# Two-layer graph network on one core: the last batch item's residual, layer norm and stores spread over three engines

## The chip, the cores and the metric

The kernel runs on one core of a Trainium2 chip. The metric is the time of one execution on the device, in microseconds (us), as the median of the runs. Inputs and outputs lie in HBM.

## The reference

There are 8 batch items with 1024 nodes and 256 features each. Each goes through two graph layers, each with a residual and a layer norm around it:

```python
x = layernorm(x + L0(x, adj))      # x1
x = layernorm(x + L1(x, adj))      # out

# L0: e = leaky_relu(sj + si + ab); alpha = adj * exp(e); transition = alpha / rowsum(alpha)
#     H = X Wk0 + (T X) Wk1 + (T T X) Wk2 + biases; relu(H)
# L1: q, k = split(x @ W_qk.T); v = x @ W_v.T
#     w = sum(q @ k.T / 8 * adj, axis=-1)          one number per node
#     w = softmax(w, axis over the 1024 nodes)     p
#     return w * v
```

What matters here is the very last piece: for each node the output row is layernorm(x1 + p * v), where p is one number per node and becomes known only when all scores of the batch item are done.

## The kernel before

The batch items go through a software pipeline of three stages: front (first-layer projections, adjacency weighting), back (the two hops, x1, q, k, v and scores) and tail (softmax p, y2 = x1 + p*v, its layer norm, the store). `slot(s, front, back, tail)` on each engine does the front of item s, the back of item s-1 and the tail of item s-2. The slots run in the order 0, 1, a hardware loop over 2 to 7, then slot 8 with back and tail only, and slot 9 with the tail alone. In slots 2 to 8 the tail is woven into other work. In slot 9 nothing else is left, and this is the part that the change touches. Work is held in node tiles: a batch item has 8 tiles of 128 nodes by 256 features (NT = 8), in two halves of 4 (TPH = 4). Each engine has its own program in its own order; semaphores tie them together.

The order of slot 9 is written out by hand. On VectorE (line 801 on) it takes the maximum of the scores, gets the sum back from TensorE, and writes p_col (L806, L808). Then for it = 3 to 6 it makes two tiles of y2 (`y2_tile`, L789: xn = v_sb * p_col + xn) and their statistics (`y2_stats`, L794). After every four tiles comes `moments` (four aggregations L758, n_mean L760, var_e L761). For each half GpSimd then makes rstd by a power (L409) and shift (L411) in `norm_scale`. ScalarE normalises tiles 0 to 3 after the first half's shift and tiles 4 and 5 after the second's (`normalise_out`, L522: v_sb = xn * rstd + shift). VectorE normalises tiles 6 and 7 (`normalise_last`, L766). SyncE stores four pairs of tiles, 256 KB each, in the order of the tiles (L337), each when its two tiles are done. It then waits for all four stores (L375), and the program ends.

v is in v_sb because ScalarE copied it there in slot 8 from the PSUM banks in which TensorE left it (L560). The banks of v tiles 5, 6 and 7 are not written again before the end. In `v_bank(False, j)` the banks of tiles 4 to 7 are gen[2], gen[0], gen[1], gen[2]: tile 7 takes the bank of tile 4.

Of the kernel before, what the change touches and what calls it, by code (L numbers as in the profile page):

```python
# [6 lines left out]
P = 128  # L7
F32 = mybir.dt.float32
F32R = mybir.dt.float32r
ALU = mybir.AluOpType  # L10
ACT = mybir.ActivationFunctionType
# [7 lines left out]
def bass_gnn_pair(nc, xT, x, adj, adjT, Wv, bv, aw, ab, Wk, bk, WqkT, WvT, out):  # L19
# [32 lines left out]
    with ExitStack() as ctx:  # L52
# [108 lines left out]
        s_out = [sem(f"s_out{i}") for i in range(NH)]  # L161
        s_last = sem("s_last")
        last_dve = sem("last_dve")

        s_const = sem("s_const")
        s_id0 = sem("s_id0")
# [106 lines left out]
        @block.sync  # L273
        def _(sp):
            def load_xt(f, c):
                if has_prior(f - 1):

                    sp.wait_ge(w_part_done, nth(f - 2, SU, SU - SR + c + 1))
                elif f == 1:

                    sp.wait_ge(xt_lo_done, nth(f - 1, XC, c + 1))
                sp.dma_start(stage[:, c, :].rearrange("p (c n) -> p c n", c=DC),
                             xT[f].rearrange("(c p) n -> p c n", p=P)[:, :, c * XCW:(c + 1) * XCW])\
                    .then_inc(s_xt[c], 16)

            def load_adj_a(f, u):

                if u >= MR:
                    sp.wait_ge(a_lo_done, nth(f, UNITS, u - MR + 1))
                elif has_prior(f):  # L290
                    sp.wait_ge(a_lo_done, nth(f - 1, UNITS, (u + MR if u + MR < UNITS else u) + 1))
                h, jt = divmod(u, NT)
                sp.dma_start(m_unit[:, u % MR, :],
                             adjT[f].rearrange("(j p) i -> p j i", p=P)[:, jt, h * HALF:(h + 1) * HALF])\
                    .then_inc(s_adja[u], 16)

            def load_adj_s(g, front, v):

                if v >= SR:
                    sp.wait_ge(w_part_done, nth(g, SU, v - SR + 1))  # L300
                elif front and v < XC:
                    sp.wait_ge(xt_lo_done, nth(g + 1, XC, v + 1))
                elif has_prior(g):
                    sp.wait_ge(w_part_done, nth(g - 1, SU, SU - SR + v + 1))
                h, it = divmod(v, NT)
                sp.dma_start(stage[:, v % SR, :],
                             adj[g].rearrange("(n p) j -> p n j", p=P)[:, it, h * HALF:(h + 1) * HALF])\
                    .then_inc(s_adjs[v % SR], 16)

            def load_weights(group, sem_):  # L310
                for dst, src in group:
                    sp.dma_start(dst, src.rearrange("(c p) n -> p c n", p=P)).then_inc(sem_, 16)


            load_weights(((wv_nat, Wv),), s_par_u)
            sp.dma_start(aw_row, aw.rearrange("a o -> o a").to_broadcast([P, 2 * D])).then_inc(s_par_u, 16)

            def slot(s, front, back, tail):
                f, g, t = s, s - 1, s - 2
                if front:  # L320
                    for c in range(XC):
                        load_xt(f, c)
                    if not has_prior(f):
                        load_weights(((w10_raw[:, :, 0:D], Wk[1]), (w10_raw[:, :, D:2 * D], Wk[0])), s_par_w10)
                    for u in range(XC):
                        load_adj_a(f, u)
                if back:
                    for v in range(XC):
                        load_adj_s(g, front, v)
                if not front and not back:  # L330
                    for i in range(TPH):
                        if i < 3:
                            sp.wait_ge(out_done, nth(t, NT, 2 * i + 2))
                        else:
                            sp.wait_ge(last_dve, 2)
                        pair = slice(2 * i, 2 * i + 2)
                        sp.dma_start(out[t].rearrange("(n p) d -> p n d", p=P)[:, pair, :], v_sb[:, pair, :])\  # L337
                            .then_inc(s_last, 16)
                    return
                for h in range(NH):  # L340
                    tiles = slice(h * TPH, (h + 1) * TPH)
                    if tail:

                        sp.wait_ge(out_done, nth(t, NT, (h + 1) * TPH))
                        sp.dma_start(out[t].rearrange("(n p) d -> p n d", p=P)[:, tiles, :],
                                     v_sb[:, tiles, :]).then_inc(s_out[h], 16)
                    if back:
                        if not tail:
                            sp.wait_ge(s_w2_ready, 1)
                            sp.wait_ge(s_bias, 2)  # L350
                        sp.dma_start(xn[:, tiles, :],
                                     x[g].rearrange("(n p) d -> p n d", p=P)[:, tiles, :]).then_inc(s_xn[h], 16)
                    if front and h == 0:
                        load_adj_a(f, XC)
                if front:
                    for u in range(XC + 1, MR):
                        load_adj_a(f, u)
                    if not has_prior(f):
                        load_weights(((wqk_raw, WqkT), (wvT_raw, WvT)), s_par_rest)
                        sp.dma_start(bk_rows, bk.rearrange("(o k) d -> o (k d)", o=1).to_broadcast([P, K * D]))\  # L360
                            .then_inc(s_par_rest, 16)
                if back:
                    for v in range(XC, SR):
                        load_adj_s(g, front, v)
                if front:
                    for u in range(MR, UNITS):
                        load_adj_a(f, u)
                if back:
                    for v in range(SR, SU):
                        load_adj_s(g, front, v)  # L370

            run_slots(sp, slot)
            for h in range(NH):
                sp.wait_ge(s_out[h], nth(B - 2, 16, 16))
            sp.wait_ge(s_last, 16 * TPH)  # L375

        @block.gpsimd
        def _(pool):
# [26 lines left out]
            def norm_scale(b, h, var, rs, sh):  # L405
# [4 lines left out]
                pool.wait_ge(rs, nth(b, 2, h + 1))  # L410
                TT(shift[:, half], n_mean[:, half], rstd[:, half], ALU.mult).then_inc(sh, 1)  # L411

            def bias_sum():
                pool.wait_ge(s_par_rest, N_REST * 16)
                TT(bias_row[:, :], bk_rows[:, 0:D], bk_rows[:, D:2 * D], ALU.add).then_inc(s_bias, 1)
                pool.wait_ge(s_bias, 1)
                TT(bias_row[:, :], bias_row[:, :], bk_rows[:, 2 * D:3 * D], ALU.add).then_inc(s_bias, 1)
                pool.wait_ge(s_bias, 2)
# [8 lines left out]
            def slot(s, front, back, tail):  # L427
# [10 lines left out]
                for it in range(NT):  # L438
                    if back:
                        pool.wait_ge(z_hi_done, nth(g, NT, it + 1))  # L440
                        TT(z_cat[:, it, D:2 * D], xw[:, it, 0:D], z_cat[:, it, 0:D].bitcast(F32), ALU.subtract)\  # L441
                            .then_inc(z_lo_done, 1)
                    if tail and it in (4, 6):
                        norm_scale(t, it // 2 - 2, var2_done, rstd2_done, shift2_done)
                if back and not tail:
                    weights_qkv_lo()
                if front:
# [36 lines left out]
        def _(act):  # L484
# [34 lines left out]
            def normalise_out(t, n):  # L519
                if n % TPH == 0:  # L520
                    act.wait_ge(shift2_done, nth(t, 2, n // TPH + 1))
                nc.scalar.activation(v_sb[:, n, :], xn[:, n, :], ACT.Identity, bias=shift[:, n:n + 1],  # L522
                                     scale=rstd[:, n:n + 1]).then_inc(out_done, 1)

            def xw_copy(f, g, back, nt):
                if back:
                    act.wait_ge(res_done, nth(g, NT, nt + 1))
# [34 lines left out]
            def slot(s, front, back, tail):  # L562
# [9 lines left out]
                for it in range(NT):  # L572
# [5 lines left out]
                    if tail and it == 1:  # L578
                        act.wait_ge(nmax_done, nth(t, 1, 1))
                        nc.scalar.activation(e_col[:, :], w_col[:, :], ACT.Exp, bias=n_max[:, :], scale=SCALE,  # L580
                                             accum_out=e_sum[:, :]).then_inc(p_exp_done, 1)
                    if tail and it == 5:
                        for n in range(TPH):
                            normalise_out(t, n)
                if front and not back:
                    w10_hi_copy()
                if front:
                    for nt in range(NT):
                        y_hi_tile(f, nt)
                    g_hi_columns(f)  # L590
                if tail:
                    normalise_out(t, TPH)
                    normalise_out(t, TPH + 1)
                    if back:
                        normalise_out(t, NT - 2)
                if front and not back:
                    for u in range(UNITS):
                        a_hi_unit(f, g, back, u)
# [58 lines left out]
        def _(dve):  # L657
# [102 lines left out]
                V.tensor_scalar(n_mean[:, half], mv[:, half, 0], -1.0, None, ALU.mult)  # L760
                V.tensor_tensor(var_e[:, half], mv[:, half, 1], var_e[:, half], ALU.add).then_inc(var, 1)  # L761

            def normalise_last(t):
                dve.wait_ge(shift2_done, nth(t, 2, 2))
                for n in (NT - 2, NT - 1):
                    V.tensor_scalar(v_sb[:, n, :], xn[:, n, :], rstd[:, n:n + 1], shift[:, n:n + 1],  # L766
                                    ALU.mult, ALU.add).then_inc(last_dve, 1)

# [31 lines left out]
            def slot(s, front, back, tail):  # L800
                f, g, t = s, s - 1, s - 2

                for it in range(NT):
                    if tail and it == 3:
# [2 lines left out]
                        dve.wait_ge(tinv_done, nth(t, 1, 1))  # L807
                        V.tensor_scalar(p_col[:, :], e_col[:, :], t_inv[:, :], None, ALU.mult).then_inc(p_done, 1)  # L808
                        dve.wait_ge(p_done, nth(t, 1, 1))
                    y2_step = tail and 3 <= it < 7  # L810
                    z_step = back and (tail or it >= 2)
                    if z_step:
                        row_sum(g, it)
# [51 lines left out]
                        row_inverse(f, it)  # L865
                        z_tile(f, it)
                if not front and not back:
                    normalise_last(t)
                if not back:
                    return  # L870

# [336 lines left out]
```

## Time and profile before

| what | value |
|---|---|
| median of 3 runs | 707.9 us (707.8 to 710.19) |
| profiled execution, its own time | 710.3 us |
| profiled execution, span from first to last instruction | 708.4 us |
| mean granted TensorE clock | 0.983 |
| busy: PE, DVE, ACT, POOL | 670.7, 449.0, 350.1, 386.3 us |
| bytes moved by DMA | 94.87 MB |

PE is TensorE, DVE VectorE, ACT ScalarE, POOL GpSimd, SP SyncE; a q behind the name is that engine's sequencer (SPq issues the stores). Times of the timeline count from the start of the span. A row of the timeline shows the start, the duration (for several instructions run together, from the first start to the last end), engine, line, operation, output and inputs, and the number of instructions. Instructions of one engine overlap a little: the start of the next lies before the end of the one ahead, so the pace is shorter than the duration. "Landing" is the time from the issue of a DMA to its last byte being reported.

### The profile page before, as it was taken

How to read it: one execution, taken by the hardware profiler on the slowest of the kernel's cores; microseconds unless marked ns; L12 is line 12 of the kernel's file. 1: busy time of each engine (PE TensorE's matmuls, PEld its weight loads, DVE VectorE, ACT ScalarE, POOL GpSimd, SP SyncE). 2: the span in 40 equal slices, each digit the busy share in tenths (PEclk: the TensorE clock that was granted, in tenths of full speed). 3: DMA queues.
4: the chain of work that ended last, by engine and by line, in shares of the span. 5: the costliest groups of instructions: out<-in, count | busy, mean ns of one | idle time of the engine just before them, and what ended most of it. 6: DMA issues, size and time to landing. Idle time of an engine off the chain costs nothing.

```text
span 708.4 us, 14848 instructions
## 1 busy us (share of the span) xinstructions
PE 670.7 (95%) x4852; PEld 630.9 (89%) x4852; DVE 449.0 (63%) x1361; ACT 350.1 (49%) x827; POOL 386.3 (55%) x436
## 2 busy tenths in 40 slices
PE   4999999999999999999999999999999999999880
PEld 4889988999889998999889998999989998899870
DVE  6733677467566676476765775666764766654466
ACT  3663276263852468343762638524683437613422
POOL 4399288535783267732884347842677328823301
PEclk9899999999999999999999999999999999999995
DMA  8344414427171541726144271725517261405031
GB/s 288 108 133 159 153 61 147 151 76 252 50 246 53 161 175 59 238 74 220 61 143 153 74 247 49 235 65 155 180 60 237 74 222 59 145 34 178 1 120 59
DMA packets 64731, 94.87 MB, mean 134 GB/s; under 512 B 5440, under 2 KB 31680, under 8 KB 64704
## 3 DMA queue, kind: packets, MB, share of 16 engines
q1 hardware_dynamic: 64144, 94.13, 40.3%
q10 hardware_dynamic: 560, 0.39, 0.2%
q8 instruction: 15, 0.25, 0.1%
q14 instruction: 12, 0.10, 0.0%
HBM read 86.11 MB, written 8.39 MB: 133 GB/s over the span
## 4 chain that ended last, share of the span: by engine, by line
PE 82%; DVE 7%; DMA 3%; ACT 3%; issue 3%; POOL 0%; ACTq 0%; DVEq 0%; POOLq 0%; SPq 0%
PE hop L917 9%; PE hop L919 9%; PE hop L918 9%; PE hop L980 8%; PE hop L981 8%; PE hop L982 8%; PE gen L917 5%; PE gen L919 5%; PE gen L918 5%; DMA stage<-adj_dram 2%; DVE stage L749 2%; PE hop L1029 2%; PE misc L917 2%; PE misc L919 2%; PE misc L918 2%
## 5 line engine op out<-in xcount | busy, mean ns | idle before, releaser
L393 POOL TENSOR_TENSOR a_lo<-m_unit,a_hi 128x512 fp32r<-128x512 f32 x128 | 163.8, 1298 | 36.0 <-ACT a_hi L517 24.9
L917 PE MATMUL hop<-z_cat,a_hi 128*128 128x256 f32 x512 | 144.8, 283 | 0.0
L919 PE MATMUL hop<-z_cat,a_lo 128*128 128x256 f32 x512 | 144.1, 281 | 0.0
L918 PE MATMUL hop<-z_cat,a_hi 128*128 128x256 f32 x512 | 144.0, 281 | 0.0
L980 PE MATMUL hop<-y_cat,a_hi 128*128 128x258 f32 x480 | 136.5, 284 | 3.2 <-DVE stage L749 1.7
L981 PE MATMUL hop<-y_cat,a_hi 128*128 128x258 f32 x480 | 136.0, 283 | 0.0
L982 PE MATMUL hop<-y_cat,a_lo 128*128 128x258 f32 x480 | 134.3, 280 | 0.0
L455 POOL TENSOR_TENSOR xn<-xw,xn 128x256 f32<-128x256 f32 x64 | 47.3, 739 | 96.8 <-ACT xw L607 96.8
L918 PEld LDWEIGHTS hop<-z_cat,a_hi 128*128 128x128 f32 x512 | 96.4, 188 | 0.0
L917 PEld LDWEIGHTS hop<-z_cat,a_hi 128*128 128x128 f32 x512 | 96.4, 188 | 0.0
L919 PEld LDWEIGHTS hop<-z_cat,a_lo 128*128 128x128 f32 x512 | 96.4, 188 | 0.0
L980 PEld LDWEIGHTS hop<-y_cat,a_hi 128*128 128x128 f32 x480 | 90.1, 188 | 4.5 <-DVE stage L749 2.6
L718 DVE SCALAR_TENSOR_TENSOR m_unit<-si_b,factor,m_unit 128x512 f32<-128x512 f32 x128 | 90.1, 740 | 5.2 <-DMA m_unit<-adjT_dram 4.9
L982 PEld LDWEIGHTS hop<-y_cat,a_lo 128*128 128x128 f32 x480 | 91.4, 190 | 0.0
L981 PEld LDWEIGHTS hop<-y_cat,a_hi 128*128 128x128 f32 x480 | 90.6, 189 | 0.0
L577 ACT CAST z_cat<-xw 128x256 fp32r<-128x256 f32 x64 | 26.1, 407 | 130.6 <-DVE xw L784 130.6
L441 POOL TENSOR_TENSOR z_cat<-xw,z_cat 128x256 fp32r<-128x256 f32 x64 | 46.8, 740 | 80.0 <-ACT z_cat L577 79.0
L607 ACT ACTIVATE xw<-xw 128x256 f32<-128x256 f32 x64 | 26.7, 417 | 114.2 <-DVE xw L850 114.2
L917 PE MATMUL gen<-w_hi,xt_hi 128*128 128x512 f32 (+1 forms) x208 | 74.0, 356 | 7.8 <-DVE w_lo L697 7.8
L517 ACT CAST a_hi<-m_unit 128x512 fp32r<-128x512 f32 x128 | 79.5, 634 | 1.1 <-DVE m_unit L718 1.1
L919 PE MATMUL gen<-w_hi,xt_lo 128*128 128x512 f32 (+1 forms) x208 | 71.8, 345 | 0.0
L918 PE MATMUL gen<-w_lo,xt_hi 128*128 128x512 f32 (+1 forms) x208 | 71.8, 345 | 0.0
(174 smaller groups left out, 1502.5 us busy)
## 6 DMA issues: line engine op xcount, KB each, us to landing
m_unit<-adjT_dram SPq DMA_DIRECT2D x128, 256.0 KB, 5.2
stage<-adj_dram SPq DMA_DIRECT2D x128, 256.0 KB, 4.0
stage<-xT_dram SPq DMA_DIRECT2D x32, 256.0 KB, 5.3
xn<-x_dram SPq DMA_DIRECT2D x16, 512.0 KB, 4.6
out_dram<-v_sb SPq DMA_DIRECT2D x14, 512.0 KB, 3.3
out_dram<-v_sb SPq DMA_DIRECT2D x4, 256.0 KB, 2.1
xw<-Wk_dram SPq DMA_DIRECT2D x2, 256.0 KB, 7.0
xn<-bk_dram SPq DMA_DIRECT2D x1, 384.0 KB, 9.1
```

Of the source, the lines that this page charges most:

```text
L393: TT(a_lo[:, jt, cols], m_unit[:, u % MR, :], a_hi[:, jt, cols].bitcast(F32), ALU.subtract)\
L441: TT(z_cat[:, it, D:2 * D], xw[:, it, 0:D], z_cat[:, it, 0:D].bitcast(F32), ALU.subtract)\
L455: TT(xn[:, it, :], xw[:, it, D:2 * D], xn[:, it, :], ALU.add).then_inc(res_done, 1)
L517: nc.scalar.copy(a_hi[:, jt, h * HALF:(h + 1) * HALF], m_unit[:, u % MR, :]).then_inc(a_hi_act, 1)
L607: nc.scalar.activation(xw[:, it, D:2 * D], xw[:, it, D:2 * D], ACT.Relu).then_inc(relu_done, 1)
L718: V.scalar_tensor_tensor(m_unit[:, u % MR, :], si_b[h][:, :], factor[:, jt, 0:1], m_unit[:, u % MR, :], ALU.max, ALU.mult).then_inc(m_done, 1)
L917: mm(o, l_hi, r_hi, start=first, stop=False)
L918: mm(o, l_hi, r_lo, start=False, stop=False)
L919: return mm(o, l_lo, r_hi, start=False, stop=last)
L980: mm(o[:, 0:YL], a_hi[:, jt, rows], y_cat[:, jt, 0:YL], start=(jt == 0), stop=False)
L981: mm(o[:, 0:YL], a_hi[:, jt, rows], y_cat[:, jt, YL:2 * YL], start=False, stop=False)
L982: last = mm(o[:, 0:YL], a_lo[:, jt, rows], y_cat[:, jt, 0:YL], start=False, stop=(jt == NT - 1))
```

## The change

All of it is in slot 9 (tail alone). Slots 0 to 8 keep their instructions.

- ScalarE multiplies v tiles 0 to 3 by p, in place in v_sb. GpSimd adds x1, one tile after the other, each when ScalarE's product is there.
- VectorE makes y2 of tiles 4 to 7 (tile 4 from v_sb, tiles 5 to 7 from PSUM), then the statistics and moments of tiles 4 to 7, then the statistics and moments of tiles 0 to 3.
- GpSimd makes rstd and shift of tiles 4 to 7 first, then those of tiles 0 to 3, behind its four additions.
- ScalarE normalises tiles 4 to 7, then 0 and 1, in place of tiles 0 to 3, then 4 and 5. VectorE normalises tiles 2 and 3.
- SyncE stores the pairs (4,5), (6,7) and (2,3); ScalarE issues the store of pair (0,1) after a wait for its own results.

```diff
@@ SyncE
-                    for i in range(TPH):
-                        if i < 3:
-                            sp.wait_ge(out_done, nth(t, NT, 2 * i + 2))
-                        else:
-                            sp.wait_ge(last_dve, 2)
-                        pair = slice(2 * i, 2 * i + 2)
-                        sp.dma_start(out[t].rearrange("(n p) d -> p n d", p=P)[:, pair, :], v_sb[:, pair, :])\
-                            .then_inc(s_last, 16)
+                    rows = out[t].rearrange("(n p) d -> p n d", p=P)
+                    for i in (2, 3):
+                        sp.wait_ge(out_done, nth(t, NT, 2 * i - 2))
+                        sp.dma_start(rows[:, 2 * i:2 * i + 2, :], v_sb[:, 2 * i:2 * i + 2, :]).then_inc(s_last, 16)
+                    sp.wait_ge(last_dve, 2)
+                    sp.dma_start(rows[:, 2:4, :], v_sb[:, 2:4, :]).then_inc(s_last, 16)
                     return
@@ GpSimd
+            def last_scale(t, h, k):
+
+                half = slice(TPH * h, TPH * h + TPH)
+                pool.wait_ge(var2_done, nth(t, 2, k))
+                TT(rstd[:, half], var_e[:, half], neg_half[:, :], ALU.pow).then_inc(rstd2_done, 1)
+                pool.wait_ge(rstd2_done, nth(t, 2, k))
+                TT(shift[:, half], n_mean[:, half], rstd[:, half], ALU.mult).then_inc(shift2_done, 1)
...
-                    if tail and it in (4, 6):
+                    if back and tail and it in (4, 6):
                         norm_scale(t, it // 2 - 2, var2_done, rstd2_done, shift2_done)
+                if tail and not back:
+                    for n in range(TPH):
+                        pool.wait_ge(pv_last, n + 1)
+                        TT(xn[:, n, :], v_sb[:, n, :], xn[:, n, :], ALU.add).then_inc(y2_pool, 1)
+                    last_scale(t, 1, 1)
+                    last_scale(t, 0, 2)
@@ ScalarE
+            def last_rows(t):
+
+                act.wait_ge(p_done, nth(t, 1, 1))
+                for n in range(TPH):
+                    nc.scalar.mul(v_sb[:, n, :], v_sb[:, n, :], p_col[:, n:n + 1]).then_inc(pv_last, 1)
+                for k, tiles in ((1, range(TPH, NT)), (2, range(2))):
+                    act.wait_ge(shift2_done, nth(t, 2, k))
+                    for n in tiles:
+                        nc.scalar.activation(v_sb[:, n, :], xn[:, n, :], ACT.Identity, bias=shift[:, n:n + 1],
+                                             scale=rstd[:, n:n + 1]).then_inc(out_done, 1)
+                act.wait_ge(out_done, nth(t, NT, TPH + 2))
+                act.dma_start(out[t].rearrange("(n p) d -> p n d", p=P)[:, 0:2, :], v_sb[:, 0:2, :])\
+                    .then_inc(s_last, 16)
...
-                    if tail and it == 5:
+                    if back and tail and it == 5:
                         for n in range(TPH):
                             normalise_out(t, n)
...
-                if tail:
-                    normalise_out(t, TPH)
-                    normalise_out(t, TPH + 1)
-                    if back:
-                        normalise_out(t, NT - 2)
+                if tail and not back:
+                    last_rows(t)
+                if back and tail:
+                    for n in range(TPH, NT - 1):
+                        normalise_out(t, n)
@@ VectorE
-            def normalise_last(t):
+            def last_moments(t, h, k):
+
+                half = slice(TPH * h, TPH * h + TPH)
+                dve.wait_ge(stats2_done, nth(t, NT, TPH * k))
+                V.memset(var_e[:, half], EPS)
+                for n in range(TPH * h, TPH * h + TPH):
+                    V.bn_aggr(mv[:, n, :], stats[:, n, :]).then_inc(aggr2_done, 1)
+                dve.wait_ge(aggr2_done, nth(t, NT, TPH * k))
+                V.tensor_scalar(n_mean[:, half], mv[:, half, 0], -1.0, None, ALU.mult)
+                V.tensor_tensor(var_e[:, half], mv[:, half, 1], var_e[:, half], ALU.add).then_inc(var2_done, 1)
+
+            def last_rows(t):
+
+                for n in range(TPH, NT):
+                    v = v_sb[:, n, :] if n == TPH else v_bank(False, n)[:, 0:D]
+                    V.scalar_tensor_tensor(xn[:, n, :], v, p_col[:, n:n + 1], xn[:, n, :], ALU.mult, ALU.add)\
+                        .then_inc(y2_done, 1)
+                for n in range(TPH, NT):
+                    dve.wait_ge(y2_done, nth(t, NT, n - TPH + 1))
+                    V.bn_stats(stats[:, n, :], xn[:, n, :]).then_inc(stats2_done, 1)
+                last_moments(t, 1, 1)
+                for n in range(TPH):
+                    dve.wait_ge(y2_pool, n + 1)
+                    V.bn_stats(stats[:, n, :], xn[:, n, :]).then_inc(stats2_done, 1)
+                last_moments(t, 0, 2)
                 dve.wait_ge(shift2_done, nth(t, 2, 2))
-                for n in (NT - 2, NT - 1):
+                for n in (2, 3):
                     V.tensor_scalar(v_sb[:, n, :], xn[:, n, :], rstd[:, n:n + 1], shift[:, n:n + 1],
                                     ALU.mult, ALU.add).then_inc(last_dve, 1)
...
-                    y2_step = tail and 3 <= it < 7
+                    y2_step = back and tail and 3 <= it < 7
...
-                    normalise_last(t)
+                    last_rows(t)
```

## Rows read from the trace of the kernel before

**Rows 1.** The page: shares of the chain that ended last, by engine

```profile
PE 82%; DVE 7%; DMA 3%; ACT 3%; issue 3%; POOL 0%; ACTq 0%; DVEq 0%; POOLq 0%; SPq 0%
```

**Rows 2.** Timeline of VectorE in slot 9, from p_col to the end

```profile
695.10 0.23 DVE L808 TENSOR_SCALAR p_col<-e_col,t_inv 128x8 f32<-128x8 f32 x1
695.36 0.88 DVE L789 SCALAR_TENSOR_TENSOR xn<-v_sb,p_col,xn 128x256 f32<-128x256 f32 x2
696.16 0.74 DVE L794 BATCH_NORM_STATS2 stats<-xn 128x6 f32<-128x256 f32 x2
...
698.40 0.17 DVE L758 BATCH_NORM_AGGREGATE mv<-stats 128x2 f32<-128x6 f32 x1
...
698.80 0.17 DVE L760 TENSOR_SCALAR n_mean<-mv 128x4 f32<-128x4 f32 x1
...
698.95 0.87 DVE L789 SCALAR_TENSOR_TENSOR xn<-v_sb,p_col,xn 128x256 f32<-128x256 f32 x2
...
701.98 0.17 DVE L758 BATCH_NORM_AGGREGATE mv<-stats 128x2 f32<-128x6 f32 x1
...
704.02 0.73 DVE L766 TENSOR_SCALAR v_sb<-xn,rstd,shift 128x256 f32<-128x256 f32 x2 [1.40 <-POOL shift L411]
```

**Rows 3.** Timeline of GpSimd in slot 9

```profile
699.11 1.18 POOL L409 TENSOR_TENSOR rstd<-var_e,neg_half 128x4 f32<-128x4 f32 x1 [28.19 <-DVE var_e L761]
...
702.70 1.01 POOL L409 TENSOR_TENSOR rstd<-var_e,neg_half 128x4 f32<-128x4 f32 x1 [2.12 <-DVE var_e L761]
```

**Rows 4.** Timeline of ScalarE in slot 9

```profile
700.61 2.07 ACT L522 ACTIVATE v_sb<-xn,shift,rstd 128x256 f32<-128x256 f32 x4 [6.39 <-POOL shift L411]
704.01 1.09 ACT L522 ACTIVATE v_sb<-xn,shift,rstd 128x256 f32<-128x256 f32 x2 [1.33 <-POOL shift L411]
```

**Rows 5.** SyncE's last stores: timeline, durations and landing, and its last wait

```profile
705.13 0.89 SPq L337 DMA_DIRECT2D out_dram<-v_sb  x2
```

```profile
L337 SPq DMA_DIRECT2D out_dram<-v_sb x4: 372/394/471, 701.7 to 705.5; - x4
```

```profile
DMA to landing us min/median/max: 2.1/2.1/2.4
```

```profile
L375 SPq EVENT_SEMAPHORE  x1: 28/28/28, 708.0 to 708.0; - x1
```

**Rows 6.** ScalarE by line: products with a scale in a column, and the one table load

```profile
L529 ACT ACTIVATE xw<-gen,factor x56: 473/487/547, 29.9 to 605.2; 128x256 f32<-128x256 f32 x56
```

```profile
L490 ACT ACT_TABLE_LOAD x1 | 1.3, 1283 | 2.3 <-issue 2.3
```

**Rows 7.** Timeline, slot 8: a ScalarE result handed to a GpSimd addition

```profile
667.17 0.42 ACT L607 ACTIVATE xw<-xw 128x256 f32<-128x256 f32 x1 [2.35 <-DVE xw L850]
```

```profile
667.67 0.74 POOL L455 TENSOR_TENSOR xn<-xw,xn 128x256 f32<-128x256 f32 x1 [2.99 <-ACT xw L607]
```

**Rows 8.** Timeline of GpSimd, slot 0: eight additions of a tile one after the other

```profile
51.76 5.60 POOL L398 TENSOR_TENSOR xw<-xw,bias_row 128x256 f32<-128x256 f32 x8
```

**Rows 9.** Timeline, slot 8: a GpSimd addition and VectorE's n_mean at the same time

```profile
658.31 0.73 POOL L455 TENSOR_TENSOR xn<-xw,xn 128x256 f32<-128x256 f32 x1 [2.18 <-ACT xw L607]
```

```profile
658.51 0.56 DVE L760 TENSOR_SCALAR n_mean<-mv 128x4 f32<-128x4 f32 x1
```

**Rows 10.** By line, min/median/max ns: VectorE with one operand in PSUM; GpSimd subtraction

```profile
L718 DVE SCALAR_TENSOR_TENSOR m_unit<-si_b,factor,m_unit x128: 727/741/752, 27.6 to 597.6; 128x512 f32<-128x512 f32 x128
```

```profile
L393 POOL TENSOR_TENSOR a_lo<-m_unit,a_hi x128: 1282/1297/1327, 29.1 to 617.9; 128x512 fp32r<-128x512 f32 x128
```

**Rows 11.** DMA issued by ScalarE at the start: timeline, then us to landing

```profile
0.74 0.51 ACTq L486 DMA_DIRECT2D xw<-Wk_dram  x1
```

```profile
xw<-Wk_dram ACTq DMA_DIRECT2D x1, 256.0 KB, 3.9
xn<-Wv_dram SPq DMA_DIRECT2D x1, 256.0 KB, 3.6
...
ab_col<-ab_dram ACTq DMA_DIRECT2D x1, 0.5 KB, 7.3
```

More of the change, by code:

```diff
@@ L163, in bass_gnn_pair @@
         last_dve = sem("last_dve")
+        pv_last = sem("pv_last")
+        y2_pool = sem("y2_pool")
         s_const = sem("s_const")
```

## The prediction

> **What bounds the kernel now.** I began with the page. TensorE holds 82% of the chain that ended last, VectorE 7% and ScalarE 3% [rows 1]. The reader is to see from it how little a change of slot 9 can touch: TensorE has nothing left to do there but two tiny jobs of the softmax. So the second view was the chain and the timelines of the last 14 us, engine by engine, because each instant there belongs to one short dependency.
>
> The path after p is this. p_col starts at 695.10 and takes 0.23, and VectorE starts on y2 at 695.36 [rows 2]. It makes eight y2 tiles and eight statistics, and aggregates twice. The first aggregation starts at 698.40 and the second at 701.98 [rows 2]. GpSimd's second power starts at 702.70 [rows 3] and ScalarE's last two tiles at 704.01, ending at 705.10 [rows 4]. SyncE issues its third store at 705.13 and the fourth right behind it: the two issues end at 706.02, and the longest issue is 0.47, so the fourth starts at about 705.55. With the longest landing, 2.4, it is down at about 707.95, and SyncE's last wait is passed at 708.0 [rows 5]. VectorE's own two tiles are done at 704.75 [rows 2], well ahead of that: their store waits only because SyncE takes the pairs in order.
>
> So from 695.36 to 702.6 VectorE is the bound, with ScalarE idle until 700.61 [rows 4] and GpSimd until 699.11 [rows 3]. Behind that it is GpSimd, ScalarE, the issues, and a landing.
>
> **Part 1: y2 of four tiles leaves VectorE.** Two y2 take 0.80 from start to start of the next kind (695.36 to 696.16), so one costs 0.40. The second half of VectorE's work, four y2 and four statistics, runs from 698.95 to 701.98, 3.03 us [rows 2]. Four y2 less is 1.60; from the statistics' side, four at 0.33 (the 0.74 for two holds one full 0.41 and one pace of 0.33) with 0.13 for the last to drain makes 1.45 left, that is 1.58 less. I take **-1.58**. The first half has the same four y2 and four statistics as before, only in another order, so its aggregation stays at 698.40. Three of its y2 read v out of PSUM instead of SBUF. I have 0.01 each for that at most, and put it to the range.
>
> **Part 2: what ScalarE and GpSimd do instead, and whether it is hidden.** ScalarE starts with p_col done, 695.36. There is no row of a product from SBUF with a scale in a column. With its input in PSUM it takes 0.49 [rows 6], and a ReLU from SBUF without that operand 0.42 [rows 7]; ScalarE's normalising, with two such operands, takes 0.59 (four in 2.07 [rows 4]). The price lies between 0.42 and 0.59; I take 0.50, nearest to the product. The first is there at 695.86. GpSimd picks up a ScalarE result 0.08 after its end (667.59 to 667.67 [rows 7]), at 695.94. Eight such additions run in 5.60, so each further one adds 0.69 and four take 2.83 [rows 8]. They end at 698.77 (698.69 to 698.86 by the bounds). ScalarE's other three products come at a faster pace than 0.69 and are hidden. The cover is VectorE's first half: n_mean would start at 698.80, the power at about 699.11. The additions fit with 0.03 to spare before n_mean and 0.34 before the power. Were they later, statistics of tiles 0 to 3 would wait too, but those need the fourth addition only at about 699.9. One table load stands in the whole trace, at the start [rows 6], so products among exponential and identity bring none. Cost on the path: 0.
>
> Here the traces show a coupling. A GpSimd addition ran from 658.31 to 659.04, and VectorE's n_mean, begun at 658.51, took 0.56 instead of 0.17 and ended just behind it [rows 9]. On the other hand VectorE with one operand in PSUM holds 727 to 752 ns over 128 instructions, and GpSimd's subtraction 1282 to 1327, though the two meet constantly [rows 10]. So y2 of tiles 5 to 7 and the statistics should pass beside the additions, tile 4 (both operands in SBUF) is over at 695.84 before the first addition, and n_mean is the one that can be caught: by the bounds, it then starts at 698.86 and costs under 0.1. The Trainium skill (SBUF — State Buffer, Who interferes with whom) says that VectorE and GpSimd share one port pair and that contention over it is an exclusive lock. The row of n_mean agrees. If that lock also held for every other VectorE instruction, the result would be the first rival below.
>
> **Part 3: rstd, shift, normalising.** The first power took 1.18 beside y2 with both operands in SBUF, the second 1.01 with VectorE idle [rows 3]. Now statistics run beside it, so I take the undisturbed run: from a power's start to ScalarE's start is 1.31 (702.70 to 704.01 [rows 3, 4]). ScalarE starts tiles 4 to 7 at 700.42 and, at a pace of 0.49, is free at 702.39. The second power starts at 702.70 - 1.58 = 701.12, so shift is ready for ScalarE at 702.43. It has just become free. Two tiles take 1.09 as before, to 703.52; VectorE's two take 0.73, to 703.17. Net still -1.58.
>
> **Part 4: the stores.** (4,5) goes at about 701.5 and (6,7) at 702.5, both long landed by the end. (2,3) goes at 703.20 on SyncE, and (0,1) at 703.55 on ScalarE instead of behind another issue: the fourth issue stood 0.42 after the third (705.55 against 705.13 [rows 5]), and that goes: **-0.42**. ScalarE's issue is longer, 0.51 against 0.37 to 0.47 [rows 11, 5]: **+0.1**. For the landing I keep 2.4, since the two last stores overlap as they did. The bounds are 2.1, the best store [rows 5], and 7.3, the worst that ScalarE issued [rows 11].
>
> The Trainium skill (DMA: Bandwidth & Descriptors, Issuing engines are not separate DMA queues) says that issuing from several engines saves only the sequencer's time. By it the saving would be the one issue and no transfer time, which is what the 0.42 is.
>
> **Sum.** -1.58 - 0.42 + 0.10 = -1.9 us. The profiled execution took 710.3, 2.4 over the median of 707.9; it would take 708.4. Carried to the median this is 706.0. About 0.5%, 3.5 us, is what a measurement of this kernel can tell from no change. The forecast is under it.
>
> **Rivals.**
> 1. *The additions wait for VectorE.* If GpSimd gets no turn until the first half's statistics are over at 698.40, the four end at 701.23, and the first power, which is queued behind them, starts there. ScalarE then starts at 702.54, is free at 704.51 and ends at 705.60, 0.50 later than before. One issue less and the longer one leave +0.2: 708.1. For it speaks the n_mean row, against it rows 10. Chance 0.07.
> 2. *ScalarE's store lands late.* This is the slower side. ScalarE issues no DMA between the start and this one. Its store at 703.55 ends the kernel, and it decides as soon as its landing passes 707.95 - 703.55 = 4.4. With 7.3 the end is at 710.85, +2.9: 710.8. The first of ScalarE's loads took 3.9, which would leave 707.45, a gain of 0.5: 707.4. Against it: SyncE's own load at that time took 3.6 [rows 11], so the start was slow for both. Chance 0.07, of which 0.02 is over the 0.5%.
> 3. *The tail ends as before, as far as it can be seen.* The median runs lie 2.4 apart (707.8 to 710.19), more than the whole effect. A slower run among the few would show 708 to 710 with the trace as forecast. Chance 0.12.
>
> **How the numbers follow.** The forecast has 0.74. Its own bounds are 705.6 (landing 2.1 and the full 1.60) to 706.6 (n_mean caught 0.1, PSUM reads 0.03, and the additions up to 0.5 late against the power). The range is 704.9 to 708.4: downwards the forecast with a run on the low side, upwards it takes in the first rival and the lighter half of the second and third. No case gives over 3.5 us of gain, since the removable terms are the 1.60, the 0.42 and 0.3 of landing; I leave 0.04 to the measurement. Slower by over 0.5% gets 0.04 (the heavy landing and a bad run), the rest, 0.92, is no difference.
>
> **What would show each step.** Right: between the two aggregations VectorE has four statistics where it had four y2 and four statistics, and the second starts about 2.0 us after the first instead of 3.58; GpSimd's four additions take 0.73 each and end before 699; n_mean stays at 0.17; ScalarE goes from tiles 4 to 7 to tiles 0 and 1 with hardly a gap; the last store is ScalarE's and lands within 2.5; from p_col to the last landing it is 10.95 instead of 12.85. Wrong: n_mean or y2 stretched beside additions, a power that starts late, or a landing of 3 and more. A difference in slots 0 to 8 would lie outside this working altogether.

## The result, and the profile after

The changed kernel has a median of 707.15 us (704.15 to 708.25, 17 runs), the kernel before 709.25 (707.8 to 712.47, 17 runs). The ratio is 0.9964, with a 95% interval of 0.9953 to 0.9975: 1.8 to 3.3 us less. In a second comparison on one chip (e9 below) the medians were 706.57 and 708.53 and the ratio 0.9970, interval 0.9959 to 0.9982. The forecast was -1.9 us. The level of 706.0 rested on the three runs shown, whose median of 707.9 lies 1.35 under that of 17. Both intervals lie wholly under 1: this measurement does tell the change from none, though it is smaller than the 0.5% that the prediction took for the limit.

The two profiled executions differ by more: spans of 708.4 and 702.3. So slot 9 has to be read by itself. I count from the start of p_col: 695.10 before, 690.85 after. VectorE in slot 9 after the change, in order of time:

```profile
690.85 0.23 DVE L860 TENSOR_SCALAR p_col<-e_col,t_inv 128x8 f32<-128x8 f32 x1
691.12 0.48 DVE L806 SCALAR_TENSOR_TENSOR xn<-v_sb,p_col,xn 128x256 f32<-128x256 f32 x1
691.52 1.26 DVE L806 SCALAR_TENSOR_TENSOR xn<-gen,p_col,xn 128x256 f32<-128x256 f32 x3
692.70 1.40 DVE L810 BATCH_NORM_STATS2 stats<-xn 128x6 f32<-128x256 f32 x4
694.14 0.17 DVE L797 BATCH_NORM_AGGREGATE mv<-stats 128x2 f32<-128x6 f32 x1
...
694.54 0.17 DVE L799 TENSOR_SCALAR n_mean<-mv 128x4 f32<-128x4 f32 x1
...
694.69 1.40 DVE L814 BATCH_NORM_STATS2 stats<-xn 128x6 f32<-128x256 f32 x4
696.14 0.17 DVE L797 BATCH_NORM_AGGREGATE mv<-stats 128x2 f32<-128x6 f32 x1
...
698.17 0.73 DVE L818 TENSOR_SCALAR v_sb<-xn,rstd,shift 128x256 f32<-128x256 f32 x2 [1.40 <-POOL shift L419]
```

The first aggregation stands at +3.29 (before +3.30), the second at +5.29 instead of +6.88: -1.59. [rows 2] GpSimd and ScalarE in the same stretch:

```profile
691.70 2.78 POOL L456 TENSOR_TENSOR xn<-v_sb,xn 128x256 f32<-128x256 f32 x4 [25.72 <-ACT v_sb L543]
694.85 1.02 POOL L417 TENSOR_TENSOR rstd<-var_e,neg_half 128x4 f32<-128x4 f32 x1 [0.38 <-DVE var_e L800]
...
696.85 1.01 POOL L417 TENSOR_TENSOR rstd<-var_e,neg_half 128x4 f32<-128x4 f32 x1 [0.70 <-DVE var_e L800]
```

```profile
691.12 1.71 ACT L543 ACTIVATE v_sb<-v_sb,p_col 128x256 f32<-128x256 f32 x4 [0.94 <-DVE p_col L860]
696.18 3.08 ACT L547 ACTIVATE v_sb<-xn,shift,rstd 128x256 f32<-128x256 f32 x6 [3.36 <-POOL shift L419]
699.29 0.41 ACTq L550 DMA_DIRECT2D out_dram<-v_sb  x1
```

The additions end at 694.48, 0.06 before n_mean starts, and n_mean keeps its 0.17. ScalarE's six normalisations are one row of 3.08 without a gap: it comes free just when the second shift is there. It ends at +8.41 instead of +10.00 [rows 4], again -1.59. SyncE's stores of (6,7) and (2,3), its last wait, and the landing of both queues:

```profile
698.28 0.39 SPq L336 DMA_DIRECT2D out_dram<-v_sb  x1
698.94 0.37 SPq L338 DMA_DIRECT2D out_dram<-v_sb  x1
```

```profile
L375 SPq EVENT_SEMAPHORE  x1: 28/28/28, 701.8 to 701.8; - x1
```

```profile
out_dram<-v_sb SPq DMA_DIRECT2D x3, 256.0 KB, 2.1
out_dram<-v_sb ACTq DMA_DIRECT2D x1, 256.0 KB, 2.5
```

The row of a last wait prints one decimal. Its record in the trace, found with a narrow window, starts at 707.95 before and at 701.80 after, and the marks of last waits below are taken from these records. From p_col to the last wait it is 10.95 instead of 12.85 [rows 2, 5]: **-1.90 us in slot 9**. As a ratio that is 0.9973, inside both intervals. The other 4.25 us between the two profiles arise before p_col, in slots whose instructions are the same (e5 and e7). The distance is 2.28 us at the first p_col of the program (131.61 against 133.89) and 3.91 at the third (295.84 against 299.75).

### The profile page after: what moved, and what is told of

It is laid out like the page before. It is cut to its first block, busy times and chain, and to the rows that moved or that the text cites. A ratio compares the mean times of both kernels' runs of the same rounds, so it can differ in the third digit from the quotient of the medians.

```text
span 702.3 us, 14852 instructions
## 1 busy us (share of the span) xinstructions
PE 671.3 (96%) x4852; PEld 632.0 (90%) x4852; DVE 445.4 (63%) x1357; ACT 352.0 (50%) x831; POOL 389.5 (55%) x440
## 4 chain that ended last, share of the span: by engine, by line
PE 86%; DVE 5%; ACT 3%; issue 2%; DMA 2%; POOL 0%; ACTq 0%; DVEq 0%
PE hop L969 9%; PE hop L970 9%; PE hop L971 9%; PE hop L1032 8%; PE hop L1033 8%; PE hop L1034 8%; PE gen L969 6%; PE gen L971 6%; PE gen L970 6%; PE hop L1144 2%; PE si_b L1144 2%; PE si_b L1145 2%; PE hop L1145 2%; PE misc L969 2%; PE hop L1081 2%
```

## The experiments

All marks count from the start of p_col.

**e1, one queue for all stores.** ScalarE's store goes back to SyncE.

```diff
-                act.wait_ge(out_done, nth(t, NT, TPH + 2))
-                act.dma_start(out[t].rearrange("(n p) d -> p n d", p=P)[:, 0:2, :], v_sb[:, 0:2, :])\
-                    .then_inc(s_last, 16)
...
                     sp.dma_start(rows[:, 2:4, :], v_sb[:, 2:4, :]).then_inc(s_last, 16)
+                    sp.wait_ge(out_done, nth(t, NT, TPH + 2))
+                    sp.dma_start(rows[:, 0:2, :], v_sb[:, 0:2, :]).then_inc(s_last, 16)
```

> The changed kernel with the store of tiles 0 and 1 issued by SyncE behind that of tiles 2 and 3. Marks count from the start of p_col; the changed kernel's last wait is passed at +10.95. My theory now: VectorE's pair is ready 0.35 before ScalarE's, so SyncE is through with its issue just when the other pair is ready, and ScalarE's queue is worth under 0.1: last wait at +11.0. Rival (the term of the prediction): one issue more stands in the way, 0.42 later, +11.35. Neither moves the ratio of the medians by more than 0.1%.

Measured: last wait at 705.03, p_col at 694.08, so +10.95; median 706.76, ratio 0.9974 (0.9965 to 0.9983). The timeline of its SyncE and the row of its last wait:

```profile
702.17 0.37 SPq L338 DMA_DIRECT2D out_dram<-v_sb  x1
702.58 0.51 SPq L340 DMA_DIRECT2D out_dram<-v_sb  x1
```

```profile
L377 SPq EVENT_SEMAPHORE  x1: 27/27/27, 705.0 to 705.0; - x1
```

The last store is issued at +8.50 instead of +8.44, and not even that 0.06 shows at the end: the last wait stands at +10.95 in both. Once VectorE's pair is sent first, ScalarE's queue brings nothing.

**e2, the stores alone, on the kernel before.** ScalarE stores (4,5), SyncE (0,1), (2,3) and (6,7).

```diff
-                    for i in range(TPH):
+                    for i in (0, 1, 3):
...
                         normalise_out(t, NT - 2)
+                    else:
+                        act.wait_ge(out_done, nth(t, NT, TPH + 2))
+                        act.dma_start(out[t].rearrange("(n p) d -> p n d", p=P)[:, 4:6, :], v_sb[:, 4:6, :])\
+                            .then_inc(s_last, 16)
```

> The kernel before, with the store of tiles 4 and 5 alone moved to ScalarE's queue; nothing else of the change. In the kernel before the last wait is passed at +12.90 after p_col's start. Theory: VectorE's pair no longer stands behind ScalarE's on SyncE, the last issue is at +10.04 instead of +10.45, and the last wait comes at +12.5, 0.4 sooner. Rival: the transfers share the same engines, the landing grows by what the issue saves, and the wait stays at +12.9.

Measured: p_col at 690.89, last wait at 703.41, +12.52, 0.33 sooner than before (0.4 expected); median 708.15 against 708.37, ratio 0.9993 (0.9983 to 1.0004). The mark moves as expected, and by too little for the medians to show it. The timeline of its two last issues, and its last wait:

```profile
700.57 0.37 SPq L337 DMA_DIRECT2D out_dram<-v_sb  x1
```

```profile
700.93 0.41 ACTq L598 DMA_DIRECT2D out_dram<-v_sb  x1
```

```profile
L375 SPq EVENT_SEMAPHORE  x1: 28/28/28, 703.4 to 703.4; - x1
```

Here the two results have to be put together. From the issue of the last but one store to the last wait it is 2.82 before (705.13 to 707.95), 2.86 after (698.94), 2.86 in e1 (702.17) and 2.84 in e2 (700.57). The last issue follows after 0.42, 0.35, 0.41 and 0.36, and from it to the last wait it is 2.40, 2.51, 2.45 and 2.48, which spreads more than twice as far. The view of DMA shows why: the transfers run into one another. In the changed kernel, from 698.7 to 702.3 in 40 slices of 0.09 us:

```profile
DMA  9951028999999999999999999999610000000000
GB/s 387 375 171 23 0 91 319 410 387 410 375 364 387 365 387 353 364 410 398 398 376 376 376 398 364 364 410 398 228 34 0 0 0 0 0 0 0 0 0 0
```

From 699.15 to 701.3 the engines move (6,7), (2,3) and (0,1), 768 KB, at 380 GB/s without a gap. On which queue the last store is issued, and 0.06 sooner or later, does not matter here; when the last 512 KB can begin does. In e2 they begin sooner (the last but one store is issued at +9.68 instead of +10.03) because VectorE's pair no longer stands behind ScalarE's. The Trainium skill (DMA: Bandwidth & Descriptors, Issuing engines are not separate DMA queues) says that DMAs of all issuing engines interleave on the same 16 engines; e1 against the changed kernel agrees, with +10.95 in both.

**e3, v of tiles 5 to 7 from SBUF instead of PSUM.**

```diff
-                    v = v_sb[:, n, :] if n == TPH else v_bank(False, n)[:, 0:D]
+                    v = v_sb[:, n, :]
```

> The changed kernel with v of tiles 5 to 7 read from SBUF instead of PSUM in VectorE's y2, so that three y2 with both operands in SBUF stand beside GpSimd's additions. Theory of the prediction, for which only n_mean is touchy: y2 stays at a pace of 0.40, the four additions at 2.78, first aggregation at +3.29, last wait +10.95. Rival, the exclusive lock for every instruction with two inputs in SBUF: additions and y2 take turns, one of the two stretches by 0.3 to 0.7 each time they meet, and the first aggregation or the fourth addition comes 0.7 to 1.4 later; last wait +11.6 to +12.3.

Measured in one profile, on VectorE and GpSimd (p_col at 693.01):

```profile
693.28 2.61 DVE L806 SCALAR_TENSOR_TENSOR xn<-v_sb,p_col,xn 128x256 f32<-128x256 f32 x4
...
697.25 0.17 DVE L797 BATCH_NORM_AGGREGATE mv<-stats 128x2 f32<-128x6 f32 x1
```

```profile
693.86 3.29 POOL L456 TENSOR_TENSOR xn<-v_sb,xn 128x256 f32<-128x256 f32 x4 [24.96 <-ACT v_sb L543]
```

Four y2 take 2.61 instead of 1.66 and the four additions 3.29 instead of 2.78. Within the four, the first two y2 keep 0.48 each and the last two take 0.94 each. The first aggregation slips from +3.29 to +4.24 and the last wait from +10.95 to +11.90. The rival is right: a y2 with both operands in SBUF and an addition hold each other up. Reading three tiles from PSUM is worth 0.95 us, half of what the change gives.

**e4, a fifth addition on GpSimd.** It adds bias_row, which is no longer needed, to itself, behind the four.

```diff
+                    TT(bias_row[:, :], bias_row[:, :], bias_row[:, :], ALU.add)
                     last_scale(t, 1, 1)
```

> The changed kernel with a fifth GpSimd addition of one tile (bias_row onto itself) behind the four. The four end at +3.63; the fifth ends at +4.32. If n_mean (normally at +3.69) is held up by a running addition, it takes 0.7 to 0.8 instead of 0.17, the first power starts at about +4.55 and VectorE's statistics of tiles 0 to 3 slip with it: last wait +11.55. Rival, no hold on n_mean: the power is only queued behind the addition and starts at +4.4, the second aggregation stays at +5.29, and ScalarE, which has no gap before its last two tiles, ends 0.4 later: +11.35. If the cover had more slack than the profile shows, nothing moves: +10.95.

Measured in one profile (p_col at 693.20, last wait at 704.51):

```profile
696.79 0.61 POOL L457 TENSOR_TENSOR bias_row<-bias_row 128x256 f32<-128x256 f32 x1
697.56 1.02 POOL L417 TENSOR_TENSOR rstd<-var_e,neg_half 128x4 f32<-128x4 f32 x1 [0.17 <-DVE var_e L801]
```

```profile
696.89 0.53 DVE L800 TENSOR_SCALAR n_mean<-mv 128x4 f32<-128x4 f32 x1
...
698.85 0.17 DVE L798 BATCH_NORM_AGGREGATE mv<-stats 128x2 f32<-128x6 f32 x1
```

n_mean takes 0.53 and ends at 697.42, just behind the addition (697.40); all of VectorE's further work is 0.36 later (the second aggregation at +5.65 instead of +5.29), and the last wait stands at +11.31. The last wait alone could not tell the hold on n_mean from the rival, which said +11.35; the second aggregation does, since the rival left it at +5.29. It is the hold. The expected +11.55 was too late, since this addition took 0.61 and ended at +4.20. The cover of the additions is thus used up: a further addition of 0.61 already costs 0.36 on the path.

**e5 and e7, the start.** GpSimd's second to fourth subtraction in slot 0 wait for VectorE's set-up: e5 on the changed kernel, e7 on the kernel before.

```diff
                         pool.wait_ge(xt_hi_done, nth(f, XC, c + 1))
+                        if not has_prior(f) and c == 1:
+                            pool.wait_ge(s_w2_ready, 1)
```

> The changed kernel; in slot 0 GpSimd's second to fourth subtraction (xt_lo) wait until VectorE has finished setting up the weights (s_w2_ready). In the six profiles so far TensorE's first real matmul starts at 15.3 or 15.4 in two and at 17.7 to 18.0 in four, with the same code in slots 0 to 8, and the tiny VectorE instructions of the set-up take 0.84 to 2.26 us beside GpSimd's subtractions. Theory: it is the same hold as on n_mean, and which of them is caught differs from run to run. Then the first matmul starts at 12.5 to 13.5 every time, and the first softmax exponential, at 129.0 to 132.5 so far, comes at 126 to 127.5: the median falls by 2 to 4 us against the changed kernel. Rival 1: the set-up waits for something else, and the first matmul stays at 15.3 or more. Rival 2: the first matmul comes sooner but slot 0 waits for its DMAs, and the exponential gains under 1 us.

> The kernel before with the wait of e5 alone. If the start is separate from the change, the gains add up: slot 9 stays at +12.90 from p_col's start to the last wait, the first matmul starts at 12.5 to 13.5, and the median is 2 to 4 us under that of the kernel before. Rival: no effect outside slot 0, under 1 us.

Measured: e5 701.21 (4 runs), ratio 0.9878 (0.9854 to 0.9903); e7 702.32 (4 runs), ratio 0.9901 (0.9881 to 0.9920). For the wait alone 2 to 4 us had been expected in both; on the kernel before it gives 6.7, and on the changed kernel 5.7 (e10). The first real matmul starts at 12.92 and 12.52. Slot 9 stays, with the last wait at +10.96 and at +12.85. VectorE at the start of the kernel before, and TensorE's first matmul:

```profile
11.05 1.24 DVE L683 TENSOR_SCALAR u_log<-u_cols 128x2 f32<-128x2 f32 x1
12.20 0.15 DVE L684 TENSOR_SCALAR u_log<-u_cols 128x2 f32<-128x2 f32 x1
12.28 1.23 DVE L686 TENSOR_SCALAR u_log<-u_cols 128x2 f32<-128x2 f32 x1
...
14.77 2.26 DVE L695 TENSOR_TENSOR w_lo<-u_log,w_hi 128x12 fp32r<-128x12 f32 x1
```

```profile
17.69 0.58 PE L917 MATMUL gen<-w_hi,xt_hi 128*128 128x262 f32 x1 [7.77 <-DVE w_lo L697]
```

GpSimd beside it:

```profile
9.64 5.06 POOL L433 TENSOR_TENSOR xt_lo<-stage,xt_hi 128x512 fp32r<-128x512 f32 x4 [8.11 <-ACT xt_hi L569]
14.67 2.33 POOL L437 TENSOR_TENSOR w_lo<-xw,w_hi 128x1024 fp32r<-128x1024 f32 x1
```

An instruction on two columns that takes 0.15 alone takes as long as the GpSimd subtraction that it meets, and w_lo waits out a whole one of 2.33. In the first profile of the changed kernel w_lo took 1.18, its last hold, and the first matmul started at 15.34. So the kernels start in two ways, whichever they are: at 15.34 and 15.43 (changed, e2), or at 17.57 to 17.97 (before, e1, e3, e4, e6, e9). That is 2.35 of the 4.25 us by which the two profiles differ ahead of p_col. What decides which of the two it is was not followed. With the wait in place (e10) the same w_lo is no longer held, and the first matmul follows it:

```profile
11.88 0.17 DVE L725 TENSOR_TENSOR w_lo<-u_log,w_hi 128x12 fp32r<-128x12 f32 x1
```

```profile
12.72 0.39 PE L971 MATMUL gen<-w_hi,xt_hi 128*128 128x262 f32 x1 [2.33 <-DVE w_lo L727]
```

**e6, groups of five and three tiles; e8, the same with another order of stores and e5's wait.** Tiles 3 to 7 are normalised first, 0 to 2 last; VectorE takes 6, 7, 1 and 2, ScalarE 3, 4, 5 and 0. Cut to the core:

```diff
-                half = slice(TPH * h, TPH * h + TPH)
+                half = slice(3, NT) if h else slice(0, 3)
...
-                for k, tiles in ((1, range(TPH, NT)), (2, range(2))):
+                for k, tiles in ((1, range(3, 6)), (2, range(1))):
...
-                for n in (2, 3):
+                for i, n in enumerate((6, 7, 1, 2)):
+                    if i % 2 == 0:
+                        dve.wait_ge(shift2_done, nth(t, 2, i // 2 + 1))
```

> The changed kernel with the tiles of slot 9 in groups of five (3 to 7) and three (0 to 2) instead of four and four: ScalarE normalises tiles 3, 4, 5 and then 0, VectorE 6 and 7 in its gap behind the last moments and 1 and 2 at the end; SyncE stores (3,4,5), (6,7), (1,2), ScalarE 0. Marks from p_col's start; the changed kernel has the second power at +6.00, ScalarE's end at +8.41 and the last wait at +10.95. Theory: after the second shift there are only three tiles left, VectorE's two end at +8.05, the last wait comes at +10.5. Rival: VectorE's normalising of 6 and 7 from SBUF holds the port against GpSimd's second power, which starts beside it and takes 1.4 to 1.8 instead of 1.01: last wait at +10.9 or later.

> e5's wait together with e6's groups of five and three, with the stores in the order in which the tiles come ready: (6,7), (3,4,5), (1,2) on SyncE and 0 on ScalarE. e6 had the arithmetic done 0.4 sooner but its three SyncE stores bunched behind +7.49, 1 MB in one stretch, and passed the last wait at +11.73. Theory: that was the transfer; with (6,7) issued at +6.65 the last 768 KB start at about +8.4 and are through at +10.4, last wait +10.5 to +10.6, 0.35 to 0.45 less than the changed kernel's +10.95. Rival: (3,4,5) with 384 KB so late costs what the third tile fewer gives: +10.9 to +11.1. The median is that of e5 or up to 0.4 lower.

Measured: e6's last wait is passed at +11.72 (704.29, p_col at 692.57), e8's at +11.04 (696.41, 685.37), against +10.95; +10.5 was expected of both. The arithmetic does end at +7.95 on ScalarE instead of +8.41 and at +8.04 on VectorE. But e6 issues its first store only at +7.49, so that all four, 1 MB, stand in one stretch, and the last 768 KB of e8, with 384 KB for three tiles in one store, are issued from +7.48 on. The rival of e8 is right: what the third tile fewer gives, the transfers take back. VectorE's normalising beside the power did no harm in e6:

```profile
698.45 0.74 DVE L823 TENSOR_SCALAR v_sb<-xn,rstd,shift 128x256 f32<-128x256 f32 x2
```

```profile
698.58 0.99 POOL L419 TENSOR_TENSOR rstd<-var_e,neg_five 128x3 f32<-128x3 f32 x1 [0.17 <-DVE var_e L803]
```

**e9 and e10, the changed kernel and e5 again, beside e8 on one chip.**

> The changed kernel as it is, beside e8 and e10 on one chip. Last wait at +10.95 from p_col's start, second to second the same as in its first profile. The first matmul at 15.3 to 15.5 or at 17.6 to 18.0, not in between, if the start falls into two cases. Median 1.8 to 2.6 us under the kernel before.

> e5 again, in more rounds. First matmul at 12.5 to 13.0, last wait +10.95. Its median was 7.8 under the kernel before where the first matmul came only 2.4 to 5.0 sooner; theory: the profiles of the other kernels caught them at the good end, and the whole comes from the start: 5 to 7 us under the changed kernel. Rival: four runs were too few, and it is 2 to 5 us under the changed kernel.

Medians: e9 706.57 (12 runs), e10 700.87 (5 runs), e8 700.12 (5 runs), the kernel before 708.53; ratios 0.9970, 0.9890 (0.9871 to 0.9909) and 0.9884 (0.9864 to 0.9903). e9's last wait stands at +10.96, e10's at +10.95. e10, the changed kernel with the one wait in slot 0, is 5.7 us under the changed kernel, and e8 can't be told from it. The two profiles differ by more, 8.26 at the last p_col, since e10's is of its fastest run. Between them the first matmul comes 5.02 sooner (17.74 and 12.72), and by the first p_col the distance is 7.51 (134.67 and 127.16). In that stretch the clock granted to TensorE differs too. The stretch from 10 to 30 us, in e9 and in e10 (the last three figures are the granted clock, the share of DMA and GB/s):

```profile
10.00:30.00 20.00, 11.61 (x69) 10.90 (x69) 13.82 (x36) 8.79 (x22) 7.39 (x7) 0.74 0.59 219
```

```profile
10.00:30.00 20.00, 16.09 (x98) 14.01 (x97) 16.63 (x46) 15.30 (x39) 14.12 (x12) 1.00 0.72 264
```

The granted clock is 0.74 there in e9 and 1.00 in e10. In e9 TensorE had stood idle for 6.87 before its first real matmul, and the next one takes 0.42, with a granted clock of 0.50 from 18 to 20 us (1.2 GHz); in e10 it had stood idle for 2.33, and the next one takes 0.28 (2.4 GHz). A short idle time does not decide it alone: in e5 it was 2.31, and the matmul took 0.42. How much of the 5.7 is the clock and how much the earlier start was not separated.

## Why the prediction was right, and where a step was not

- *VectorE is the bound after p, and four y2 less give 1.58.* Right: 1.59 at the second aggregation, at the second power and at ScalarE's end.
- *ScalarE's products and GpSimd's additions are hidden.* Right, and as tightly as the sum said: 0.03 to spare before n_mean in the forecast, 0.06 in the trace. e4 shows that a fifth addition no longer fits.
- *Only n_mean can be caught.* Right for the changed kernel; tile 4 was over, at 691.60, before the first addition at 691.70. The hold is wider than that step needed: e3 shows it on y2 with both operands in SBUF, e5 and e7 on the set-up. The first rival's mechanism is thus real, and the order and the PSUM operands keep it out. The Trainium skill (SBUF — State Buffer, Who interferes with whom) speaks of an exclusive lock on the pair of ports that VectorE and GpSimd share; e3's 2.61 and the start's 2.26 agree. A power does not lock VectorE out in this way: in e6 one of 0.99 (1.01 for four columns alone) ran beside two normalisings of 0.74 (0.73 alone).
- *The first power runs undisturbed.* Right in size, 1.02. The reason given, that it had met a y2 with both operands in SBUF, fits every profile with four tiles in a group: 1.18 in the three with the old order (before, e2, e7), 1.02 in the seven with the new one. It was not tested by itself, and the number of columns matters as well: in e6 a power on five columns took 1.17 beside statistics, and one on three columns 0.99 beside VectorE's normalising.
- *The stores: -0.42 for an issue saved, +0.10 for ScalarE's longer one.* The step that failed in its cause, with a sum that came out by luck. Behind ScalarE's end the trace gives -0.31 (-1.90 against -1.59), and the sum had -0.32. The last issue does come 0.42 nearer to ScalarE's end (0.03 behind it instead of 0.45), but not because it is on another queue: e1 moves it back to SyncE and costs nothing. The gain comes from VectorE's pair being sent first, when it is ready first: the last but one store is issued 1.94 sooner (+8.09 instead of +10.03), and the end follows it by 2.82 to 2.86 us in four kernels, since the transfers are back to back. The prediction had seen that VectorE's pair only waited its turn on SyncE, and booked nothing for it. The +0.10 was wrong in kind: ScalarE's issue took 0.41, not 0.51, and a landing counts from the start of the issue. What grew by 0.11 is the time from the last issue to the last wait, 2.40 to 2.51, which the prediction had left as it was.
- *A late landing on ScalarE's queue* did not come: 2.5.
- *Medians.* The medians lie 1.96 (e9) and 2.10 us (17 runs) apart, the ratios say 2.1 and 2.5. Both intervals hold the 1.90 of slot 9, so no rest is shown. The two profiles alone would have said 6.1.

## What to carry to other kernels

Where VectorE is the last bound and GpSimd is given part of its work, give VectorE the operands that lie in PSUM: beside GpSimd's additions that was worth 0.95 us of 11. Then look at the small VectorE instructions on the path, since they wait for whole GpSimd instructions. At the very end of a kernel read the DMA view before moving a store to another queue: if the last transfers are back to back, what counts is when that stretch can begin and how many bytes stand in it (e6 and e8), and not the queue of the last store. So send first what is ready first. And compare the stretch that was changed, mark by mark, when one profile may differ from another by more than the change elsewhere.

## What the runs showed that I had not expected

The costliest effect of GpSimd on VectorE that these runs met is not in slot 9 but in the first 18 us: a handful of set-up instructions of 0.15 us each wait for subtractions of 1.3 and 2.3 us, and TensorE waits for them. One wait that keeps three subtractions back brings the first matmul from 15.3 to 18.0 down to 12.5 to 12.9 and the median from 706.57 to 700.87, more than twice what the change gives. The other thing is how exactly slot 9 repeats: the changed kernel passed the last wait at +10.95 and +10.96 in its two profiles, while the time of p_col lay at 690.85 and 693.75.
